# State-space scan laid out column by column, with more of the weighting by C on GpSimd

**Profiler page.** How to read it: one execution, slowest core, us unless ns; L and a number is a source line. 1 busy time by engine, 2 the same in 40 slices (tenths; PEclk the granted TensorE clock), 3 DMA queues, 4 the chain that set the end, 5 groups by cost and what they waited for, 6 DMA issues and landing times.

```text
span 1551.1 us, 23691 instructions
## 1 busy us (share of the span) xinstructions
PE 1347.4 (87%) x8128; PEld 732.7 (47%) x8128; DVE 1207.2 (78%) x1755; ACT 1025.0 (66%) x1732; POOL 916.1 (59%) x476
## 2 busy tenths in 40 slices
PE   6786888687589889989988889999999999999987
PEld 2245677232133333333333455555555655555553
DVE  2895444378899999999995788888888888888862
ACT  4463344588545655555553788888889888888863
POOL 0357234002699999999982566555665565566540
PEclk9786899899899999999998999999999999999999
DMA  3401211101344334345531211111202121211100
GB/s 106 126 14 35 62 54 40 58 24 36 90 109 106 98 101 115 101 127 155 170 93 23 49 42 35 26 44 28 48 16 49 29 49 29 48 42 35 35 22 28
DMA packets 68188, 96.89 MB, mean 62 GB/s; under 512 B 13754, under 2 KB 28516, under 8 KB 67812
## 3 DMA queue, kind: packets, MB, share of 16 engines
q1 hardware_dynamic: 64612, 90.11, 21.9%
q0 software_dynamic: 2304, 4.74, 0.9%
q10 hardware_dynamic: 1152, 0.53, 0.1%
HBM read 63.86 MB, written 8.41 MB: 47 GB/s over the span
## 4 chain that ended last, share of the span: by engine, by line
PE 43%; DVE 16%; ACT 11%; issue 6%; POOL 2%; DMA 0%; DVEq 0%; ACTq 0%; SPq 0%; POOLq 0%
DVE ssm_state L1658 8%; PE at_two L1979 7%; PE glu_bank L1915 5%; DVE ssm_seen L1667 5%; PE at_one L2075 5%; ACT home_dt L2184 4%; PE glu_bank L1896 4%; PE ssm_bank L1340 4%; PE at_two L1957 4%; PE at_two L2009 3%; PE at_one L1987 3%; PE glu_bank L1941 2%; PE ssm_bank L1374 2%; POOL ssm_dbu L1559 2%; PE ssm_bank L1383 1%
## 5 line engine op out<-in xcount | busy, mean ns | idle before, releaser
L2194 POOL TENSOR_TENSOR at_direct<-at_direct,home_u 128x1024 f32<-128x1024 f32 x64 | 151.1, 2361 | 276.0 <-DVE home_u L2285 276.0
L1559 POOL TENSOR_TENSOR ssm_dbu<-ssm_dtu,ssm_b_all 128x1024 f32<-128x1024 f32 x128 | 298.5, 2363 | 23.8 <-DMA ssm_b_all<-ssm_b_rows 20.4
L1488 ACT ACTIVATE ssm_bank<-home_dt,ssm_decay 128x512 f32<-128x512 f32 x256 | 175.0, 691 | 155.9 <-DVE ssm_state L1658 154.2
L1340 PE MATMUL ssm_bank<-ssm_seen,ident 128*128 128x512 f32 x512 | 250.5, 614 | 30.3 <-DVE ssm_seen L1667 21.6
L1340 PEld LDWEIGHTS ssm_bank<-ssm_seen,ident 128*128 128x128 f32 x512 | 96.1, 194 | 152.8 <-issue 93.0
L1658 DVE TENSOR_TENSOR_SCAN ssm_state<-ssm_bank,ssm_carry,ssm_dbu 128x512 f32<-128x512 f32 x128 | 155.5, 1270 | 0.7 <-POOL ssm_dbu L1559 0.7
L1658 DVE TENSOR_TENSOR_SCAN ssm_state<-ssm_bank,ssm_dbu 128x512 f32<-128x512 f32 x128 | 147.6, 1206 | 4.1 <-POOL ssm_dbu L1559 2.9
L1979 PE MATMUL at_two<-home_u,at_hs 128*128 128x512 f32 x256 | 126.5, 617 | 7.6 <-ACT at_kT L2122 5.5
L2199 POOL TENSOR_TENSOR home_z<-home_z,at_inv 128x1024 f32<-128x1024 f32 x64 | 121.6, 1900 | 18.7 <-DVE at_inv L2296 18.7
L2322 DVE TENSOR_REDUCE at_peak<-at_scores 128x8 f32<-128x1024 f32 x64 | 78.2, 1223 | 62.3 <-PE at_scores L2042 51.0
L2205 POOL TENSOR_TENSOR at_direct<-at_direct,at_rnorm 128x1024 f32<-128x1024 f32 x64 | 122.0, 1906 | 0.2
(11 more groups left out here) (270 smaller groups left out, 3152.8 us busy)
## 6 DMA issues: line engine op xcount, KB each, us to landing
ssm_b_all<-ssm_b_rows SPq DMA_DIRECT2D x128, 256.0 KB, 3.4
at_v_mix<-at_v SPq DMA_DIRECT2D x112, 128.0 KB, 2.4
ssm_c_all<-ssm_b_rows SPq DMA_DIRECT2D x40, 256.0 KB, 3.6
at_hs<-branch SPq DMA_DIRECT2D x64, 128.0 KB, 2.3
moe_w<-in_moe_w SPq DMA_DIRECT2D x16, 256.0 KB, 6.0
home_z<-moe_to_experts SPq DMA_DIRECT2D x36, 64.5 KB, 1.8
x<-in_x SPq DMA_DIRECT2D x8, 256.0 KB, 3.5
branch<-moe_from_experts SPq DMA_DIRECT2D x8, 256.0 KB, 4.2
```

The costliest lines, as they stand in the source:

```text
L1340: last = nc.tensor.matmul(bank[Y0 + half][:], ident[:], seen[:, n % 2, half], start=n == 0, stop=n == STATES - 1)
L1488: nc.scalar.activation(bank[DA0 + half][:], chunk_of(dt[:, half], t), ACT.Exp, scale=decay[:, half, n:n + 1]).then_inc(r[f"da{half}"], 1)
L1559: nc.gpsimd.tensor_tensor(dbu[:, i % RING], dtu[:, t % 2], b_all[:, i % B_RING:i % B_RING + 1, :].broadcast_to([P, 2, CH]), ALU.mult).then ...
L2194: nc.gpsimd.tensor_tensor(direct[:, n % TURNED], direct[:, n % TURNED], crossed[n % 2], ALU.add).then_inc(s["added"], 1)
```

**Starting point.**

| | before |
|---|---|
| time, median of 3 (lowest to highest) | 1536.89 us (1534.42 to 1537.1) |
| span of the profiled execution | 1551.1 us |
| busy PE / DVE / ACT / POOL | 87% / 78% / 66% / 59% |
| chain of waits, shares of the scan's lines | DVE state L1658 8%, DVE seen L1667 5%, PE sum L1340 4%, POOL dbu L1559 2% |

**Reference program.**

```python
def step(s, inp):
    d, u_i, b_i, c_i = inp
    s = s * jnp.exp(d[..., None] * A) + (d * u_i)[..., None] * b_i[:, None, :]
    y = jnp.einsum('bdn,bn->bd', s, c_i)
    return (s, y)
s0 = jnp.zeros((u.shape[0], D_INNER, D_STATE), u.dtype)
_, ys = lax.scan(step, s0, inputs)
```

**Change tried.** GpSimd multiplies by C for the eight odd states of each chunk, where it was five. `dtu`, `dbu` and `state` keep their size, but column c of half h lies at 2c+h, so the halves of a column are neighbours (4 bytes apart) and the columns of a half are 8 bytes apart. For GpSimd's two multiplications the innermost dimension is now the half, and the row of B or C has a step of zero there. `seen` stays half by half, so GpSimd writes it with the halves 2,048 bytes apart in its innermost dimension.

```diff
-APART = (2, 5, 8, 11, 15)
+APART = (1, 3, 5, 7, 9, 11, 13, 15)
...
+        dtu_by_column = dtu[:].rearrange("p a h c -> p a (h c)").rearrange("p a (c h) -> p a c h", h=2)
+        state_by_column = state[:].rearrange("p a h c -> p a (h c)").rearrange("p a (c h) -> p a c h", h=2)
+        dbu_by_column = dbu[:].rearrange("p a h c -> p a (h c)").rearrange("p a (c h) -> p a c h", h=2)
...
-                    nc.scalar.activation(carry[:, n], state[:, n % RING, :, CH - 1], ACT.Copy
+                    nc.scalar.activation(carry[:, n], state_by_column[:, n % RING, CH - 1], ACT.Copy
...
-                nc.gpsimd.tensor_tensor(dtu[:, t % 2], dt[:, :, t * CH:(t + 1) * CH], u[:, :, t * CH:(t + 1) * CH],
+                nc.gpsimd.tensor_tensor(dtu_by_column[:, t % 2].rearrange("p c h -> p h c"),
+                                        dt[:, :, t * CH:(t + 1) * CH], u[:, :, t * CH:(t + 1) * CH],
                                         ALU.mult).then_inc(r["dtu"], 1)
...
-                    nc.gpsimd.tensor_tensor(dbu[:, i % RING], dtu[:, t % 2],
-                                            b_all[:, i % B_RING:i % B_RING + 1, :].broadcast_to([P, 2, CH]), ALU.mult
+                    nc.gpsimd.tensor_tensor(dbu_by_column[:, i % RING], dtu_by_column[:, t % 2],
+                                            b_all[:, i % B_RING].unsqueeze(2).broadcast_to([P, CH, 2]), ALU.mult
                                             ).then_inc(r["dbu"], 1)
...
-                    nc.gpsimd.tensor_tensor(seen[:, j % 2], state[:, j % RING],
-                                            c_all[:, a % 2:a % 2 + 1].broadcast_to([P, 2, CH]), ALU.mult
+                    nc.gpsimd.tensor_tensor(seen[:, j % 2].rearrange("p h c -> p c h"), state_by_column[:, j % RING],
+                                            c_all[:, a % 2].unsqueeze(2).broadcast_to([P, CH, 2]), ALU.mult
                                             ).then_inc(r["seen_apart"], 1)
...
-                        nc.vector.tensor_tensor_scan(state[:, i % RING, half], bank[DA0 + half][:],
-                                                     dbu[:, i % RING, half], start, ALU.mult, ALU.add
+                        nc.vector.tensor_tensor_scan(state_by_column[:, i % RING, :, half], bank[DA0 + half][:],
+                                                     dbu_by_column[:, i % RING, :, half], start, ALU.mult, ALU.add
                                                      ).then_inc(r[f"state{half}"], 1)
...
-                    nc.vector.tensor_tensor(seen[:, j % 2], state[:, j % RING],
+                    nc.vector.tensor_tensor(seen[:, j % 2], state_by_column[:, j % RING].rearrange("p c h -> p h c"),
                                             bank[C0][:].unsqueeze(1).broadcast_to([P, 2, CH]),
                                             ALU.mult).then_inc(r["seen"], 1)
```

**Effect.** New time over old: 1.0061, so slower.

| | before | after |
|---|---|---|
| time, median (lowest to highest) | 1536.99 us (1534.42 to 1537.53) | 1545.62 us (1542.76 to 1547.29) |
| ratio after to before, 95% interval | | 1.0061 (1.0047 to 1.0076) |
| span of the profiled execution | 1551.1 us | 1543.2 us |
| start of the first scan to start of the last | 395.5 to 817.1: 421.6 us | 377.7 to 807.4: 429.7 us |
| busy in the scan's stretch: VectorE | 409.59 of 422.9 us | 384.96 of 431.0 us |

The kernel became slower by 0.6%. The spans don't show it: the profiled execution of before spent 395.5 us ahead of its first scan, in code that the change doesn't touch, where all later profiles spent 376.7 to 378.8 us. So the stretches of the scan are compared, and there the loss is 8.1 us, about the loss of the timed runs (8.6 us).

What follows compares the result with a forecast made beforehand. VectorE and GpSimd, both nearly full, bound the scan; GpSimd's 200 operations at 381 us would fall below VectorE's roughly 400, ending the scan about 25 us earlier after a few us of waits: 1512 us, range 1500 to 1568 us.

Steps and rivals of the forecast that it cites:

- VectorE bounds the scan before, with GpSimd close behind: In the scan, both engines are nearly full, VectorE at 48.56 and GpSimd at 48.12 of 50 us; the fuller sets its length.
- the prediction's sum for that case: GpSimd's 200 operations staying at 2.36 us or above fill 472 us and bound; kernel about 1578 us; slower overall: 0.37.
- VectorE's operations keep their times at a step of 8 bytes: In the scan, VectorE's scans and remaining multiplications cost the same at the new step; 28.8 us of multiplications leave VectorE.
- GpSimd's price, 1.906 us for an operation: GpSimd's multiplications in the scan: a repeat of two already brings 1.906 us for 2.363, so 200 operations take 381 us.
- "Almost nothing is won" at 2.13 us: GpSimd in the scan: if the saving goes by reads spared, an operation takes about 2.13 us and GpSimd has 427 us.
- TensorE "doesn't bind": In the scan, TensorE, at 44.63 of 50 us, sheds a little spreading of C and is not the bound.
- The added loads of C hide: In the scan, loads of C rows, 64 for 40, should hide, with the DMA engines half busy.

**Why the prediction was wrong.**

The change put the two halves of a column side by side, so that GpSimd multiplies by a factor that repeats twice innermost, and gave GpSimd eight of sixteen states to weight by C, where it had five. I forecast 1512 us, 25 us less than before; measured were 1545.62 us, 8.6 us more than before (1536.99), inside the range of 1500 to 1568 us but on the other side.

**VectorE bounds the scan before, with GpSimd close behind: right.** VectorE was busy 409.6 of the 422.9 us of the scan's stretch, GpSimd 394.2. With the new layout and the old five states VectorE was busy 408.7 of 418.4 us and the kernel took 1531.49 us; with the eight states and the old layout GpSimd was busy 448.5 of 456.5 us and it took 1569.19 (the prediction's sum for that case, 1578 us, was 9 us too high).

**VectorE's operations keep their times at a step of 8 bytes: right.** The scans took 1,264 and 1,202 ns after, 1,270 and 1,206 before; the multiplication 1,201 and 1,202. Nor does GpSimd's write with halves 2,048 bytes apart cost anything (2,146 ns against 2,144).

**GpSimd's price, 1.906 us for an operation, taken from a factor that repeats 64 times: wrong, and the first reason for the miss.** A repeat of two gives 2.144 us, about half of that saving. The saving goes by the repeats: 2.363, 2.144, 2.018 and 1.901 us for 1, 2, 4 and 128, close to 1.901 plus 0.462 divided by the repeat. The prediction had this case beside the other, at 2.13 us, and held it for the less likely. With the price at 1.901 us and all else as in the changed kernel it took 1514.35 us, so for the price that the forecast was made with, its 1512 us nearly hold, though VectorE wasn't full there (383 of 402.9 us). The Trainium skill, on the page "GPSIMD Engine Reference", section "2.1 Instruction dispatch", says that the two operands of such a multiplication share one read port and take turns; that the price falls with each read of the repeated operand that is spared agrees with this.

**"Almost nothing is won" at 2.13 us: wrong too, and this is what turned no gain into a loss.** The sum compared the engines' totals, 427 us of GpSimd against a scan of about 430. Both were too high, as some 20 us of GpSimd's operations lie ahead of the first scan: in the scan's stretch of the changed kernel GpSimd was busy 408 us, and the stretch before was 422.9 us long. And GpSimd's total alone gives a scan that is a little shorter than before: with one operation of GpSimd per chunk, the product dt*u for the next chunk, moved from state 8 to state 14 and nothing else changed, GpSimd was busy without a gap, a chunk took 52.57 us (before: 52.8), and the kernel 1528.14 us. In the changed kernel a chunk took 54.8 us. There that operation stands right ahead of the stretch in which TensorE has most to do, the sums with the MLP of the previous chunk between them. GpSimd was full, so the operation made a weighted state late; TensorE waited 3.18 us for it, its granted clock fell to 0.70 and 0.87 of full speed in the next two stretches of 4 us, and two groups of matmuls took 2.74 and 2.86 us instead of 1.88. TensorE then stood on the chain of waits for 18.7 us of the chunk, and at its end GpSimd waited for TensorE (0.55 and 1.6 us a chunk), time that a full engine can't win back.

The low clock is, by an estimate, most of that loss. In a kernel in which each factor repeats four times and all else is as in the changed one, two chunks with the same wait of TensorE of 2.60 us took 51.49 us at full clock and 53.17 at the lower one, 1.7 us apart; taken over to the changed kernel, where all six middle chunks had the low clock, that is 1.7 of the 2.2 us lost in each. The kernel before has the operation at the same place, but GpSimd had 22 operations a chunk and VectorE was the bound; the clock stayed at 1.00 in the MLP's stretch. That GpSimd's slack hid the operation there agrees with the kernel with the price at 1.901 us: with all 25 operations in their places TensorE waited 1.5 to 2.2 us there, and the clock fell in only two of six chunks. With three matmuls per chunk taken out of the MLP the changed kernel took 1527.05 us, with GpSimd's work as it was, although TensorE's wait of 3.0 us and in four of six chunks the low clock remained: what costs is TensorE's slow start together with the length of what follows.

**TensorE "doesn't bind": wrong.** It was read from 44.63 busy of 50 us, an average over stages of a chunk in which TensorE has much and little to do. Already before, the chain of waits ran on TensorE for 13.6 us of a chunk, and after for 18.7. With seven states on GpSimd, VectorE and GpSimd were busy 393 and 392 of 427.8 us, neither full, and the kernel took 1538.22 us; TensorE's lines had the largest share of the chain.

**The added loads of C hide: right.** In the scan's stretch of the changed kernel no wait of GpSimd is put down to a DMA; the 20.4 us for a row of B stand ahead of the first scan in both kernels.

**The main cause of the measured outcome** is therefore GpSimd, filled to the brim by 25 operations a chunk at 2.144 us for a multiplication by B or C, with its extra operation, the product for the next chunk, ahead of TensorE's heaviest stretch: 17.5 us of the time depend on that place alone (1545.62 to 1528.14 us), twice the 8.6 us that were lost; and 31.3 us on the price (1545.62 to 1514.35 us). The two overlap and don't add up.

**What to carry to other kernels.**

A price is taken from a row of the same access pattern. Where one factor repeats, the number of repeats is part of the pattern, and a small one brings a part only (here half for two, three quarters for four).

When work is moved to an engine until it is as full as its partner, the engines' totals are a lower bound of the stage and no forecast. Look in one period for the place where each engine's load is bunched, and whether one bunch comes right ahead of another engine's; moving a single operation there can be worth more than the work that was rebalanced.

An engine that is 85% busy on average can still be the chain for a third of each period, and a short wait of TensorE can cost by the clock that falls after it (here some 1.7 us of a chunk) where the wait alone costs next to nothing. The chain of waits over one period shows it; the average doesn't.

**What the runs showed of the hardware.**

- GpSimd's multiplication of 1,024 float32 values per partition by a factor with a step of zero innermost took 2.363, 2.144, 2.018 and 1.901 us for 1, 2, 4 and 128 repeats. The step of its output didn't matter, 4 bytes or 2,048 (2,144 and 2,146 ns); `dtu`, with two unrepeated inputs and an output step of 8 bytes, took 2.385 us against 2.358 at 4 bytes.
- In the changed kernel TensorE's clock fell after a stretch of 4 us in which TensorE was busy 1.36 us; by stretches of 2 us from 516 us on it was 0.91, 0.50, 0.74 and 1.00 again, and matmuls of the MLP took between 592 and 1,061 ns. By the Trainium skill, "TensorE: Matmul & The Clock Gate", "Part 1: The HAM clock gate", the clock gate passes either 1.2 or 2.4 GHz. The trace agrees: the stretch at 0.50 lies wholly at the lower level, and 0.70 and 0.87 are stretches of 4 us that hold both.
- The same wait of TensorE was followed by either level: after 2.60 us the clock stayed at 1.00 in one chunk and fell in another of the same kernel, after 2.15 us too. Such a fall cost 1.6 to 1.8 us of a chunk of 51 to 55 us where TensorE had its full work, and 0.2 to 0.4 us with three matmuls fewer.
